# Keeping the diagonal score block instead of transposing it, in the second layer of a two-layer graph kernel

## Chip, cores and metric

The kernel runs on one core of one Trainium2 chip. The metric is device time in microseconds (us), the median of three runs. A profile is one further execution of the same program with the hardware profiler on. Engines: PE is TensorE, DVE VectorE, ACT ScalarE, POOL GpSimd, SP SyncE, whose queue issues loads and stores.

## What is computed

```python
h = jnp.maximum(_layernorm(x), 0.0)
x = x + first_layer(h, adj)             # not touched by the change
h = jnp.maximum(_layernorm(x), 0.0)
# second layer, N = 2048 nodes, D = 256
node_att = softmax(h @ node_w, axis=0)
g = h @ edge_w
e = g @ g.T                             # symmetric
e = jnp.where(adj > 0, e, NEG_BIG)      # adj is not symmetric
edge_att = softmax(e, axis=1)
x = x + adj * (node_att * edge_att) @ (h @ weight) + bias
```

## The kernel before

The second layer works on 16 rows of blocks, a block being 128 x 128 nodes; "row i" means block row i. Everything is in float32, split for PE into a high and a low part (`_hi`, `_lo`), so that each product is three matmuls.

Row i computes the scores of blocks i to 15 alone (`score_half`, at most two halves of eight blocks, line 320). These scores serve twice. As *own* blocks of row i, they get row i's mask (`masked_half`, DVE, L1050, which also yields the row's maximum), are exponentiated (`exp_own`, ACT, L686), turned by PE (`transpose_quarter`, L1467, four blocks a quarter, PSUM banks 4 and 5 in turn), and evacuated from PSUM by ACT (`transposed_hi`, L693) and DVE (`transposed_lo`, L1114) into `pt_hi` and `pt_lo`. As *kept* blocks of the later rows k > i they need no turning, because the scores are symmetric: `keep_half` (DVE) adds the transposed mask and writes them to `kept`. For the second half that is one instruction (L1063), for the first one instruction a block (L1068). When row k comes, `kept_minus_max` (DVE, L1124) subtracts the row maximum, which PE has spread over the partitions (`spread_maximum`, L1457), in chunks of four blocks; `kept_exp` and `kept_hi` (ACT, L701, L708) and POOL's subtraction (L469) follow.

So row i has i kept blocks and 16 - i own ones, the diagonal block among the own ones. `quarter_products` (PE, L1483 to L1485) multiplies the 16 blocks, four at a time, with the values; a quarter waits for the low parts of the kept blocks and of the own blocks in it. `finish_row` (DVE) scales and adds, and SP stores the row.

DVE also keeps the running maxima of kept columns: `first_maxima` (L1076) for rows up to 7, `column_maxima` (L1088) for later ones; PE turns them (`column_maximum`, L1452). The order of each engine is written out by hand in one loop over i, with n = i + 1: in iteration i PE issues row n's scores, row i's transpositions, row i's products, and the spread of row n's maximum after one or two quarters; DVE finishes an earlier row, masks row n, evacuates row i, keeps row n's strip, subtracts the maximum from row n's kept blocks, updates the column maxima. The semaphores order the engines.

SP loads the masks, and the transposed masks' strips, in two buffers `mask_t0` (seven blocks) and `mask_t1` (eight). A strip's load waits until the strip before it in its buffer has been kept; ACT then scales it (`make_mask_t`, L659).

Of the kernel before, what the change touches and what calls it, by code (L numbers as in the profile page):

```python
# [16 lines left out]
def build_two_graph_blocks(nc: bass.Bass, x, adj, adj_t, W_sa, a_sa, W_gcnb, b_gcnb, Wa, ba, Wb, bb,  # L17
# [6 lines left out]
    P = 128  # L24
# [3 lines left out]
    GT = 4  # L28
# [17 lines left out]
    with ctx:  # L46
# [13 lines left out]
        bias_bc = sb("bias_bc", [P, D])  # L60
# [4 lines left out]
        with early, l0:  # L65
# [7 lines left out]
            ab_hi = sb("ab_hi", [P, NT, 2, DE], f32r, l0)  # L73
            ab_lo = sb("ab_lo", [P, NT, 2, DE], f32r, l0)
            adj_ring = sb("adj_ring", [P, NT, GN], f32r, l0)
            e_hi = sb("e_hi", [P, ER, 2, GN], f32r, l0)
            e_lo = sb("e_lo", [P, ER, 2, GN], f32r, l0)
            sl_bc = sb("sl_bc", [P, N], f32, l0)
# [12 lines left out]
            coef_a = sb("coef_a", [P, GT], f32, l0)  # L91

# [15 lines left out]
        kept = sb("kept", [P, NT - HALF, NT - 1, P])  # L108
# [22 lines left out]
        o_sb = sb("o_sb", [P, 2, D])  # L131
# [67 lines left out]
        kexp_ready, khi_ready, klo_ready = sem("kexp_ready"), sem("khi_ready"), sem("klo_ready")  # L199
        cmr_ready = sem("cmr_ready")  # L200
# [67 lines left out]

        def kept_span(i, h):
            return max(i + 1, h * HALF), (h + 1) * HALF  # L270
# [6 lines left out]
        def kept_column(i, j0, j1):  # L277

            if i >= HALF:
                return kept[:, i - HALF, j0:j1, :]  # L280
            at = NT - 1 - i
            return kept[:, HALF - 1 - i, at + j0:at + j1, :]
# [4 lines left out]
        def strip_turn(i, h):  # L287

            strips = [(n, g) for n in range(NT - 1) for g in range(2) if kept_span(n, g)[0] < kept_span(n, g)[1]]
            return [u for u in strips if strip_slot(*u) == strip_slot(i, h)].index((i, h))  # L290

        def strip_before(i, h):

            strips = [(n, g) for n in range(NT - 1) for g in range(2) if kept_span(n, g)[0] < kept_span(n, g)[1]]
            return [u for u in strips if strip_slot(*u) == strip_slot(i, h)][strip_turn(i, h) - 1]

        def kept_chunk(i, q):
            return 4 * q, min(4 * q + 4, i)

        def chunk_count(i, q):  # L300
            return sum((n + 3) // 4 for n in range(i)) + q + 1

        def own_quarters(i):
            return range(i // 4, 4)

        def own_quarter_count(i, q):
            return sum(len(own_quarters(n)) for n in range(i)) + q - i // 4 + 1
# [20 lines left out]
        def _(sp):  # L328
# [9 lines left out]
            sp.dma_start(bias_bc[:, :], bias.partition_broadcast(P)).then_inc(vec_loaded, 16)  # L338
# [62 lines left out]
        def _(pool):  # L401
# [45 lines left out]
            nc.gpsimd.tensor_scalar(bias_bc[:, :], bias_bc[:, :], 0.5, None, ALU.add).then_inc(xbias_ready, 1)  # L447
# [12 lines left out]
            for g in range(NG):  # L460

                xs = x_sb[:, g * GT:(g + 1) * GT, :]
                nc.gpsimd.tensor_tensor(xs, xs, bias_bc[:, :].unsqueeze(1).broadcast_to([P, GT, D]), ALU.add
                                        ).then_inc(xbias_ready, 1)
            for i in range(1, NT):
                for q in range((i + 3) // 4):
# [7 lines left out]
        def _(act):  # L474
# [206 lines left out]
            def exp_own(i):  # L681

                act.wait_ge(nmax_ready, i + 1)
                for k0, k1 in ((0, HALF), (HALF, NT)) if i == 0 else ((i, NT),):
                    w = em[:, i % 2, k0 * P:k1 * P]
                    nc.scalar.activation(w, w, ACT.Exp, bias=neg_max[:, i % 2:i % 2 + 1]).then_inc(p_ready, 1)  # L686

            def transposed_hi(i, q):

                j0 = max(4 * q, i)  # L690
# [26 lines left out]
            for i in range(NT):  # L717
                n = i + 1
                quarters = list(own_quarters(i))
                chunks = (n + 3) // 4 if n < NT else 0  # L720
                if i > 0:
                    kept_hi(i, (i + 3) // 4 - 1)
# [24 lines left out]
        def _(dve):  # L747
# [324 lines left out]
            def first_maxima(i):  # L1072

                if 2 <= i < HALF:
                    dve.wait_ge(kept_ready, kept_count(i - 1, 0))
                    nc.vector.tensor_reduce(first_max[:, :], kept_column(i, 0, i).rearrange("p j n -> p n j"), AX.X,  # L1076
                                            ALU.max).then_inc(first_ready, 1)

            def column_maxima(j):

                if 1 <= j < NT - 1:
                    k0, k1 = kept_span(j, 1)
                    k0, k1 = k0 - HALF, k1 - HALF
# [25 lines left out]
            def transposed_lo(i, q):  # L1109

                j0 = max(4 * q, i)
# [6 lines left out]

            def kept_minus_max(i, q):
# [3 lines left out]
                dve.wait_ge(mbc_done, i)  # L1123
                nc.vector.tensor_tensor(w, w, ps[:, row_bank(i), 0:P].unsqueeze(1).broadcast_to([P, j1 - j0, P]),  # L1124
                                        ALU.add).then_inc(sub_ready, 1)

            def finish_row(i):
# [9 lines left out]
                dve.wait_ge(xbias_ready, 2 + i // GT)  # L1137
# [24 lines left out]
            for i in range(NT):  # L1162
                n = i + 1
                quarters = list(own_quarters(i))
                chunks = (n + 3) // 4 if n < NT else 0
# [33 lines left out]
        def _(pe):  # L1199
# [238 lines left out]
            def column_maximum(i):  # L1438
# [4 lines left out]
                elif i < HALF:  # L1443
                    pe.wait_ge(first_ready, i - 1)
                    found = first_max[:, :]
# [4 lines left out]
                if before > 0:  # L1450
                    pe.wait_ge(sub_ready, chunk_count(before, (before + 3) // 4 - 1))
# [8 lines left out]
            def transpose_quarter(i, q):  # L1460
# [4 lines left out]
                for j in range(max(4 * q, i), 4 * q + 4):  # L1465
# [5 lines left out]
            def quarter_products(i, q):  # L1471
# [27 lines left out]
            for i in range(NT):  # L1499
# [15 lines left out]
                else:  # L1515
# [6 lines left out]
                    pe.wait_ge(p_ready, i + 2)  # L1522
# [31 lines left out]
```

## Time and profile before

| | |
|---|---|
| three runs | 380.06, 381.08, 381.47 us; median 381.08 |
| the profiled execution | 380.6 us |
| its span, first to last instruction | 378.9 us |
| granted TensorE clock, mean | 1.000 |
| PE / DVE / ACT / POOL busy | 98% / 83% / 70% / 22% of the span |
| second layer's rows | from about 216 us to the end |

Times in the rows below are us from the start of the span. A busy share is an average over stages; a record of PE includes the pipeline's delay, so records of neighbours overlap. The idle time ahead of an instruction stands in brackets with what ended it ("issue" where the profile shows nothing).

### The profile page before, as it was taken

What the parts mean: (1) busy time and instruction counts of PE and PEld (TensorE: products, weight loads), DVE (VectorE), ACT (ScalarE), POOL (GpSimd) and SP (SyncE); (2) the same over time, 40 slices, a digit from 0 to 9 for tenths busy, and PEclk for the clock granted to TensorE, in tenths of its full rate; (3) what the DMA queues carried; (4) which work ended last, traced back from release to release, by engine and by line L of the source; (5) the groups of instructions that cost most, each with busy time, mean ns of one, the idle gap of its engine ahead of it and who ended that gap; (6) DMA issues with size and microseconds to landing.
All of it is one profiled execution on the core that took longest, in us unless ns stands there. A gap on an engine that the chain in (4) does not pass through costs nothing.

```text
span 378.9 us, 7615 instructions
## 1 busy us (share of the span) xinstructions
PE 372.3 (98%) x2885; PEld 357.3 (94%) x2885; DVE 313.2 (83%) x636; ACT 264.3 (70%) x416; POOL 83.9 (22%) x92
## 2 busy tenths in 40 slices
PE   7999999999999999999999999999999999999996
PEld 3999999999999999999988989999999999999996
DVE  5985899988998799879799779868999976766762
ACT  5875988886968697868266667656567766666771
POOL 4640000010001005000103700011211222345563
PEclk9999999999999999999999999999999999999999
DMA  7963255433344343000070056444345432312001
GB/s 237 286 181 104 80 143 166 143 111 112 112 112 111 111 111 112 0 0 2 0 248 18 2 152 203 146 147 123 108 138 150 151 93 78 80 51 55 16 17 42
DMA packets 21710, 40.26 MB, mean 106 GB/s; under 512 B 2072, under 2 KB 9008, under 8 KB 21680
## 3 DMA queue, kind: packets, MB, share of 16 engines
q1 hardware_dynamic: 12936, 22.82, 19.5%
q0 software_dynamic: 8448, 16.78, 15.3%
q8 instruction: 18, 0.29, 0.3%
q10 hardware_dynamic: 296, 0.27, 0.2%
q14 instruction: 12, 0.10, 0.1%
HBM read 37.76 MB, written 2.10 MB: 105 GB/s over the span
## 4 chain that ended last, share of the span: by engine, by line
PE 92%; DMA 3%; DVE 2%; issue 1%; ACT 1%; SPq 0%
PE ps L320 16%; PE ps L1368 8%; PE ps L1354 8%; PE ps L1353 8%; PE ps L1370 8%; PE ps L1369 8%; PE ps L1483 8%; PE ps L1485 8%; PE ps L1484 8%; PE ps L1467 3%; PE ps L1277 2%; PE ps L1288 2%; PE ps L1285 2%; DMA mask_t<-in_adj_t_dram 1%; DMA x_sb<-in_x_dram 1%
## 5 line engine op out<-in xcount | busy, mean ns | idle before, releaser
L1483 PE MATMUL ps<-s_hi,pt_hi 128*128 128x258 f32 x256 | 75.2, 294 | 0.1
L1368 PE MATMUL ps<-ab_hi,e_hi 128*128 128x258 f32 x256 | 72.4, 283 | 0.0
L1485 PE MATMUL ps<-s_hi,pt_lo 128*128 128x258 f32 x256 | 72.2, 282 | 0.0
L1369 PE MATMUL ps<-ab_lo,e_hi 128*128 128x256 f32 x256 | 72.1, 282 | 0.0
L1370 PE MATMUL ps<-ab_hi,e_lo 128*128 128x258 f32 x256 | 72.1, 281 | 0.0
L1484 PE MATMUL ps<-s_lo,pt_hi 128*128 128x256 f32 x256 | 71.9, 281 | 0.0
L469 POOL TENSOR_TENSOR pt_lo<-kept,pt_hi 128x512 fp32r<-128x512 f32 (+3 forms) x36 | 43.6, 1238 | 114.0 <-ACT pt_hi L708 114.0
L1353 PE MATMUL ps<-ab_hi,adj_ring 128*128 128x258 f32 x256 | 61.9, 282 | 0.0
L1354 PE MATMUL ps<-ab_lo,adj_ring 128*128 128x258 f32 x256 | 61.8, 282 | 0.0
L1484 PEld LDWEIGHTS ps<-s_lo,pt_hi 128*128 128x128 f32 x256 | 48.6, 190 | 0.0
L1370 PEld LDWEIGHTS ps<-ab_hi,e_lo 128*128 128x128 f32 x256 | 48.6, 190 | 0.0
L1483 PEld LDWEIGHTS ps<-s_hi,pt_hi 128*128 128x128 f32 x256 | 48.3, 189 | 0.3 <-DVE pt_lo L1114 0.3
L1369 PEld LDWEIGHTS ps<-ab_lo,e_hi 128*128 128x128 f32 x256 | 48.6, 190 | 0.0
L1353 PEld LDWEIGHTS ps<-ab_hi,adj_ring 128*128 128x128 f32 x256 | 48.4, 189 | 0.0
L1354 PEld LDWEIGHTS ps<-ab_lo,adj_ring 128*128 128x128 f32 x256 | 48.4, 189 | 0.0
L1485 PEld LDWEIGHTS ps<-s_hi,pt_lo 128*128 128x128 f32 x256 | 48.3, 189 | 0.0
L1368 PEld LDWEIGHTS ps<-ab_hi,e_hi 128*128 128x128 f32 x256 | 48.3, 189 | 0.0
L579 ACT ACTIVATE ew<-ew 128x1024 f32<-128x1024 f32 x32 | 34.0, 1063 | 13.9 <-DVE ew L889 13.5
L889 DVE SCALAR_TENSOR_TENSOR ew<-ew 128x1024 f32<-128x1024 f32 x32 | 39.2, 1224 | 4.3 <-ACT ew L572 2.6
L572 ACT ACTIVATE ew<-sl_bc,s_right 128x512 f32<-128x512 f32 (+1 forms) x64 | 42.3, 711 | 0.1
L1050 DVE CUSTOM_DVE_ANT_0 em<-ps,mask 128x1024 f32<-128x1024 f32 (+7 forms) x24 | 21.8, 908 | 24.4 <-issue 24.1
L693 ACT CAST pt_hi<-ps 128x512 fp32r<-128x512 f32 (+3 forms) x40 | 20.0, 523 | 31.1 <-PE ps L1467 30.9
(161 smaller groups left out, 821.6 us busy)
## 6 DMA issues: line engine op xcount, KB each, us to landing
adj_ring<-in_adj_t_dram POOLq DMA_DIRECT2D x16, 1024.0 KB, 5.6
mask<-in_adj_dram SPq DMA_DIRECT2D x10, 512.0 KB, 4.0
mask_t<-in_adj_t_dram SPq DMA_DIRECT2D x8, 512.0 KB, 3.8
out_dram<-o_sb SPq DMA_DIRECT2D x16, 128.0 KB, 1.7
x_sb<-in_x_dram SPq DMA_DIRECT2D x2, 512.0 KB, 6.6
mask_t<-in_adj_t_dram SPq DMA_DIRECT2D x2, 448.0 KB, 6.1
mask<-in_adj_dram SPq DMA_DIRECT2D x2, 448.0 KB, 6.0
sl_bc<-sl_dram SPq DMA_DIRECT2D x1, 768.0 KB, 4.1
```

Source lines behind the costliest of these rows:

```text
L320: last = nc.tensor.matmul(pe_out, a(k), b(k), start=(n == 0 and k == 0), stop=(n == 2 and k == KD - 1))
L469: nc.gpsimd.tensor_tensor(pt_lo[:, j0:j1, :], kept_column(i, j0, j1), pt_hi[:, j0:j1, :].bitcast(f32), ALU.subtract).then_inc(klo_ready, 1)
L572: last = nc.scalar.activation(ew[:, p % EW, h, :], sl_bc[:, bass.ds(b * GN, GN)], ACT.Identity, bias=s_right[:, 2 * p + h:2 * p + h + 1])
L889: nc.vector.scalar_tensor_tensor(out=w, in0=w, scalar=SLOPE, in1=w, op0=ALU.mult, op1=ALU.max).then_inc(ew_z, 1)
L1353: nc.tensor.matmul(ps[:, 4 + t, 0:DX], lhs, ab_hi[:, j, 1, 0:DX], start=(j == 0), stop=False)
L1354: last = nc.tensor.matmul(ps[:, 4 + t, 0:DX], lhs, ab_lo[:, j, 1, 0:DX], start=False, stop=(j == NT - 1))
L1368: nc.tensor.matmul(ps[:, t, 0:DX], hi, ab_hi[:, j, 0, 0:DX], start=(j == 0), stop=False)
L1369: nc.tensor.matmul(ps[:, t, 0:D], hi, ab_lo[:, j, 0, 0:D], start=False, stop=False)
L1370: last = nc.tensor.matmul(ps[:, t, 0:DX], lo, ab_hi[:, j, 0, 0:DX], start=False, stop=(j == NT - 1))
L1483: nc.tensor.matmul(o[:, 0:DX], pt_hi[:, j, :], s_hi[:, j, :], start=(j == 0), stop=False)
L1484: nc.tensor.matmul(o[:, 0:D], pt_hi[:, j, :], s_lo[:, j, :], start=False, stop=False)
L1485: last = nc.tensor.matmul(o[:, 0:DX], pt_lo[:, j, :], s_hi[:, j, :], start=False, stop=(j == NT - 1))
```

## The change

The diagonal block of every row but 0 and 7 becomes a kept block. Row i then has i + 1 kept blocks, and 15 - i to be turned (`kept_blocks`, `own_from`). The row's maximum still comes from the masked own half, which keeps the diagonal. So for these rows one transposition, one block of the own exponential and one block of evacuation go; one block of the transposed mask (load, scaling), of keeping, of subtraction and of the kept exponential, high and low part come. Rows 4, 8 and 12 get one more chunk; rows 3, 11 and 15 one own quarter less.

The last chunk of rows 8 to 15 has its low part from DVE (`last_chunk_lo`) instead of POOL. `kept_minus_max` waits for the row's strip to be kept. Row 15 has a strip of its own. To make room, `kept` grows from 15 to 17 blocks a slot, `first_max` lies in a spare one, `mask_t0` holds eight blocks, `bias_bc` lies in one half of the output buffer `o_sb`, and some tensors of the first layer are declared in another order.

```diff
-        bias_bc = sb("bias_bc", [P, D])
+        o_sb = sb("o_sb", [P, 2, D])
+        bias_bc = o_sb[:, 1, :]
...
-        kept = sb("kept", [P, NT - HALF, NT - 1, P])
+        kept = sb("kept", [P, NT - HALF, NT + 1, P])
...
-        first_max = sb("first_max", [P, P])
+        first_max = kept[:, NT - HALF - 1, NT, :]
...
-        mask_t0 = sb("mask_t0", [P, HALF - 1, P])
+        mask_t0 = sb("mask_t0", [P, HALF, P])
...
+        def kept_blocks(i):
+            return i + 1 if i not in (0, HALF - 1) else i
+
+        def own_from(i):
+            return kept_blocks(i)
+
         def kept_span(i, h):
-            return max(i + 1, h * HALF), (h + 1) * HALF
+            return max(kept_from(i), h * HALF), (h + 1) * HALF
+
+        def kept_from(i):
+            return i if kept_blocks(i) > i else i + 1
...
         def kept_chunk(i, q):
-            return 4 * q, min(4 * q + 4, i)
+            return 4 * q, min(4 * q + 4, kept_blocks(i))
+
+        def chunks_of(i):
+            return (kept_blocks(i) + 3) // 4 if i < NT else 0
+
+        def pool_chunks(i):
+            return chunks_of(i) - (i >= HALF)
...
         def own_quarters(i):
-            return range(i // 4, 4)
+            return range(own_from(i) // 4, 4)
...
             for i in range(1, NT):
-                for q in range((i + 3) // 4):
+                for q in range(pool_chunks(i)):
...
             def exp_own(i):
...
-                for k0, k1 in ((0, HALF), (HALF, NT)) if i == 0 else ((i, NT),):
...
+                    for k0, k1 in ((0, HALF), (HALF, NT)) if i == 0 else ((own_from(i), NT),):
...
             def transposed_lo(i, q):
 
-                j0 = max(4 * q, i)
+                j0 = max(4 * q, own_from(i))
...
+            def last_chunk_lo(i):
+
+                q = chunks_of(i) - 1
+                j0, j1 = kept_chunk(i, q)
+                dve.wait_ge(khi_ready, chunk_count(i, q))
+                nc.vector.tensor_tensor(pt_lo[:, j0:j1, :], kept_column(i, j0, j1),
+                                        pt_hi[:, j0:j1, :].bitcast(f32), ALU.subtract).then_inc(last_lo_ready, 1)
+
             def kept_minus_max(i, q):
...
                 dve.wait_ge(mbc_done, i)
+                dve.wait_ge(kept_ready, kept_count(i, 1))
...
-                dve.wait_ge(xbias_ready, 2 + i // GT)
+                dve.wait_ge(xbias_ready, 2 if i == 0 else 1 + NG)
...
                 for q in quarters[2:] if n < HALF else quarters[1:] if n == HALF else quarters:
                     transposed_lo(i, q)
+                if i >= HALF:
+                    last_chunk_lo(i)
                 if n < NT:
                     keep_half(n, 1)
...
-                for j in range(max(4 * q, i), 4 * q + 4):
+                for j in range(max(4 * q, own_from(i)), 4 * q + 4):
...
-                if 4 * q < i:
-                    pe.wait_ge(klo_ready, chunk_count(i, q))
-                if 4 * q + 4 > i:
+                if q < pool_chunks(i):
+                    pe.wait_ge(klo_ready, pool_count(i, q))
+                elif 4 * q < kept_blocks(i):
+                    pe.wait_ge(last_lo_ready, i - HALF + 1)
+                if 4 * q + 4 > own_from(i):
                     pe.wait_ge(ptlo_ready, own_quarter_count(i, q))
```

## Rows read from the trace of the kernel before

**Rows 1.** The page: busy time of each engine, share of the span, instructions.

```profile
PE 372.3 (98%) x2885; PEld 357.3 (94%) x2885; DVE 313.2 (83%) x636; ACT 264.3 (70%) x416; POOL 83.9 (22%) x92
```

**Rows 2.** What PE waited for, 200 to 379 us: total, times, longest.

```profile
PE ps L1452 <- DVE kept L1068: 0.2, 1, 0.2
```

**Rows 3.** The chain that ended last: start, us, what; rows 0, 5, 6, 7.

```profile
224.75 5.65 DMA mask_t<-in_adj_t_dram
...
287.64 0.44 PE ps L1467 x4
...
290.94 0.11 PE ps L1457
...
298.08 0.44 PE ps L1467 x4
...
307.33 0.87 PE ps L1467 x8
```

**Rows 4.** Busy time by stretch: length, engines, granted clock, DMA share, GB/s.

```profile
222.00:224.00 2.00, 1.84 (x11) 1.66 (x11) 1.93 (x6) 0.38 (x1) 0.00 (x0) 1.00 1.00 325
...
283.00:294.00 11.00, 11.00 (x85) 10.43 (x84) 10.72 (x22) 6.87 (x12) 2.96 (x3) 1.00 0.51 152
294.00:304.00 10.00, 10.00 (x76) 9.47 (x76) 9.75 (x20) 8.15 (x12) 2.42 (x3) 1.00 0.51 156
304.00:313.90 9.90, 9.90 (x76) 9.37 (x75) 7.72 (x16) 6.13 (x11) 2.28 (x3) 1.00 0.39 98
```

**Rows 5.** Groups by line and shape, 255 to 380 us: busy, mean ns of one.

```profile
L469 POOL TENSOR_TENSOR pt_lo<-kept,pt_hi 128x512 fp32r<-128x512 f32 x24 | 31.4, 1332 | 71.7 <-ACT pt_hi L708 71.7
L1124 DVE TENSOR_TENSOR kept<-kept,ps 128x512 f32<-128x512 f32 x24 | 15.3, 679 | 0.7 <-PE ps L1457 0.5
...
L1467 PE MATMUL ps<-ident,em 128*128 128x128 f32 x91 | 12.9, 273 | 0.0
...
L1124 DVE TENSOR_TENSOR kept<-kept,ps 128x384 f32<-128x384 f32 x4 | 2.2, 544 | 0.0
```

**Rows 6.** DVE's timeline, rows 3 to 7: start, us, instruction, [idle before].

```profile
251.33 0.88 DVE L1068 TENSOR_TENSOR kept<-ps,mask_t 128x128 f32<-128x128 f32 x4
...
277.04 1.22 DVE L1050 CUSTOM_DVE_ANT_0 em<-ps,mask 128x1024 f32<-128x1024 f32 x1 [0.60 <-issue]
...
286.40 1.14 DVE L1114 TENSOR_TENSOR pt_lo<-ps,pt_hi 128x384 fp32r<-128x384 f32 x2
287.69 1.22 DVE L1050 CUSTOM_DVE_ANT_0 em<-ps,mask 128x1024 f32<-128x1024 f32 x1
...
293.86 1.95 DVE L1088 TENSOR_TENSOR col_max<-col_max,kept 128x1024 f32<-128x1024 f32 x1
...
297.08 1.01 DVE L1114 TENSOR_TENSOR pt_lo<-ps,pt_hi 128x256 fp32r<-128x256 f32 x2
298.13 1.22 DVE L1050 CUSTOM_DVE_ANT_0 em<-ps,mask 128x1024 f32<-128x1024 f32 x1
...
302.71 1.22 DVE L1088 TENSOR_TENSOR col_max<-col_max,kept 128x1024 f32<-128x1024 f32 x1
```

**Rows 7.** POOL's timeline: rows 6, 14 and 15.

```profile
293.44 2.97 POOL L469 TENSOR_TENSOR pt_lo<-kept,pt_hi 128x512 fp32r<-128x512 f32 x2 [8.04 <-ACT pt_hi L708]
...
361.43 4.51 POOL L469 TENSOR_TENSOR pt_lo<-kept,pt_hi 128x512 fp32r<-128x512 f32 x4 [2.69 <-ACT pt_hi L708]
368.25 4.77 POOL L469 TENSOR_TENSOR pt_lo<-kept,pt_hi 128x512 fp32r<-128x512 f32 x4 [2.31 <-ACT pt_hi L708]
```

**Rows 8.** DVE's timeline in row 14's iteration.

```profile
364.77 0.41 DVE L1114 TENSOR_TENSOR pt_lo<-ps,pt_hi 128x256 fp32r<-128x256 f32 x1
365.71 2.35 DVE L1124 TENSOR_TENSOR kept<-kept,ps 128x512 f32<-128x512 f32 x4 [0.53 <-PE ps L1457]
```

**Rows 9.** PE's timeline: row 15's first product.

```profile
369.82 0.36 PE L1483 MATMUL ps<-s_hi,pt_hi 128*128 128x258 f32 x1
```

**Rows 10.** ACT's timeline: row 1's second strip.

```profile
230.42 1.06 ACT L659 ACTIVATE mask_t<-mask_t 128x1024 f32<-128x1024 f32 x1 [1.96 <-DMA mask_t<-in_adj_t_dram]
```

More of the change, by code:

```diff
@@ L91, in build_two_graph_blocks @@
             coef_a = sb("coef_a", [P, GT], f32, l0)
+            ab_hi = sb("ab_hi", [P, NT, 2, DE], f32r, l0)
+            ab_lo = sb("ab_lo", [P, NT, 2, DE], f32r, l0)
+            adj_ring = sb("adj_ring", [P, NT, GN], f32r, l0)
+            e_hi = sb("e_hi", [P, ER, 2, GN], f32r, l0)
+            e_lo = sb("e_lo", [P, ER, 2, GN], f32r, l0)
+            sl_bc = sb("sl_bc", [P, N], f32, l0)
             yb, ya = z_sb[:, 0, :, :], z_sb[:, 2, :, :]
@@ L130, in build_two_graph_blocks @@
         row_coef = sb("row_coef", [P, 2])
-        o_sb = sb("o_sb", [P, 2, D])
         v_sb = sb("v_sb", [P, NT])
@@ L280, in kept_column @@
                 return kept[:, i - HALF, j0:j1, :]
-            at = NT - 1 - i
+            at = NT - i
             return kept[:, HALF - 1 - i, at + j0:at + j1, :]
@@ L287, in strip_turn, with pool_count @@
         def strip_turn(i, h):
-            strips = [(n, g) for n in range(NT - 1) for g in range(2) if kept_span(n, g)[0] < kept_span(n, g)[1]]
+            strips = [(n, g) for n in range(NT) for g in range(2) if kept_span(n, g)[0] < kept_span(n, g)[1]]
             return [u for u in strips if strip_slot(*u) == strip_slot(i, h)].index((i, h))
         def strip_before(i, h):
-            strips = [(n, g) for n in range(NT - 1) for g in range(2) if kept_span(n, g)[0] < kept_span(n, g)[1]]
+            strips = [(n, g) for n in range(NT) for g in range(2) if kept_span(n, g)[0] < kept_span(n, g)[1]]
             return [u for u in strips if strip_slot(*u) == strip_slot(i, h)][strip_turn(i, h) - 1]
         def kept_chunk(i, q):
-            return 4 * q, min(4 * q + 4, i)
+            return 4 * q, min(4 * q + 4, kept_blocks(i))
[3 more added lines that the diff above has]
+            return chunks_of(i) - (i >= HALF)
+        def pool_count(i, q):
+            return sum(pool_chunks(n) for n in range(i)) + q + 1
         def chunk_count(i, q):
-            return sum((n + 3) // 4 for n in range(i)) + q + 1
+            return sum(chunks_of(n) for n in range(i)) + q + 1
         def own_quarters(i):
-            return range(i // 4, 4)
+            return range(own_from(i) // 4, 4)
         def own_quarter_count(i, q):
-            return sum(len(own_quarters(n)) for n in range(i)) + q - i // 4 + 1
+            return sum(len(own_quarters(n)) for n in range(i)) + q - own_from(i) // 4 + 1
         def row_bank(i):
@@ L337, in _ @@
             sp.dma_start(bgc_bc[:, :], b_gcnb.partition_broadcast(P)).then_inc(vec_loaded, 16)
-            sp.dma_start(bias_bc[:, :], bias.partition_broadcast(P)).then_inc(vec_loaded, 16)
+            sp.dma_start(bias_bc, bias.partition_broadcast(P)).then_inc(vec_loaded, 16)
             sp.dma_start(gate_bias[:, 0:1], ba.partition_broadcast(P)).then_inc(vec_loaded, 16)
@@ L719, in _ @@
                 quarters = list(own_quarters(i))
-                chunks = (n + 3) // 4 if n < NT else 0
+                chunks = chunks_of(n)
                 if i > 0:
-                    kept_hi(i, (i + 3) // 4 - 1)
+                    kept_hi(i, chunks_of(i) - 1)
                 if 1 < n < HALF:
@@ L1164, in _ @@
                 quarters = list(own_quarters(i))
-                chunks = (n + 3) // 4 if n < NT else 0
+                chunks = chunks_of(n)
                 if 0 < i < HALF:
@@ L1444, in column_maximum @@
                     pe.wait_ge(first_ready, i - 1)
-                    found = first_max[:, :]
+                    found = first_max
                 else:
@@ L1450, in column_maximum @@
                 if before > 0:
-                    pe.wait_ge(sub_ready, chunk_count(before, (before + 3) // 4 - 1))
+                    pe.wait_ge(sub_ready, chunk_count(before, chunks_of(before) - 1))
                 nc.tensor.transpose(ps[:, row_bank(i), 0:P], found, ident[:, :]).then_inc(colt_done, 1)
@@ L1521, in _ @@
                         score_half(n, 1)
-                    pe.wait_ge(p_ready, i + 2)
+                    if quarters:
+                        pe.wait_ge(p_ready, i + 2)
                     for q in quarters[1:] if n == HALF else quarters:
```

25 lines of the change are left out of this document (10 added, 15 removed).

## Prediction

> **What bounds the kernel now.** I read the page first: TensorE (PE) is busy for 372.3 of 378.9 us [rows 1]. Then the list of what PE waits for: behind 200 us it names one wait for another engine, 0.2 us [rows 2]. The table by stretches says the same of the rows that the change touches: PE is busy in all of each stretch, at a granted clock of 1.00, which is the upper level, 2.4 GHz [rows 4]. So in the second layer the time is the sum of what PE issues, and the chain that ended last gives its price: eight transpositions of own blocks advance it by 0.87 us, 0.109 us each [rows 3].
>
> The same table shows the second thing. VectorE (DVE) is busy for 10.72 of 11.00 and 9.75 of 10.00 us while rows 5 and 6 are multiplied, and has room again after that (7.72 of 9.90) [rows 4]. DVE's timeline shows how close that is. A visible pause precedes row 5's second masked half (0.60 us); row 6's starts at 287.69, right behind work that ended at 286.40 + 1.14 = 287.54; row 7's at 298.13 behind 297.08 + 1.01 = 298.09 [rows 6]. DVE runs level with PE there and holds it up nowhere yet.
>
> **The change part by part.** *Transpositions.* Each of the 14 rows other than 0 and 7 turns one block less, and PE has nothing to hide behind: 14 x 0.109 = 1.53 us less. This is the whole gain. Row 15 then turns nothing at all. One transposition's own record lasts 0.273 us [rows 5], but the records overlap: eight in 0.87 us [rows 3]. The Trainium skill ("TensorE: Matmul & The Clock Gate", Part 4: PE-mode transpose) gives about 275 ns in a kernel's context; the trace agrees as to one record and not as to the spacing, and by 275 ns the gain would be 3.85 us, an estimate from that page.
>
> *ScalarE.* One block less to exponentiate and evacuate in the own part, one more in the kept part and in the transposed mask. It is busy for 6.87 of 11.00 us and 8.15 of 10.00 [rows 4]: hidden, cost nothing. If that room went, its exponentials would be late for the next row's transpositions.
>
> *DVE, rows 1 to 7.* For rows 1 to 6 the first half keeps one block more, a separate instruction: four take 0.88 us [rows 6], so +0.20 with their overlap. Evacuating the low part loses one block and subtracting the maximum gains one. The first is 0.13 (1.14 against 1.01 for a pair one block shorter [rows 6]), the second 0.679 - 0.544 = 0.135 [rows 5]: they cancel, but for row 4, whose fifth block opens a chunk of its own (+0.07 more). The subtraction now waits for the strip before it; instructions without a wait overlap by some 0.09 us, as in that pair of 1.01 (about 0.42 + 0.68), so I take +0.10. Queued behind it are all later subtractions, the column maxima and the previous row's finish. Per row: +0.30, while PE gets 0.109 quicker.
>
> Now the pauses. Before row 5's second half: 0.60 - 0.37 - 0.11 = 0.12 left. Before row 6's: 0.15 - 0.30 - 0.11, so DVE is 0.26 late there. What is late next is the evacuation of row 6's first transposed quarter, for which PE's third quarter waits, as the two share a PSUM bank. Before, it ended at 297.08 + 1.01 - 0.60 (the second instruction's part) = 297.49, and PE turned that quarter at 298.08 [rows 3, 6]: 0.59 to spare. After: 0.26 + 0.10 late, against 0.59 - 0.11: 0.12 to spare. That would just fit, were it not for GpSimd (POOL).
>
> *The port of DVE and POOL.* The column maximum over 1024 elements took 1.22 us in row 7 but 1.95 in row 6, where POOL's subtraction had begun at 293.44, before its start at 293.86 [rows 6, 7]. So this instruction, both of whose inputs lie in SBUF, waits for a running one of POOL, up to 1.33 us [rows 5]. The Trainium skill ("SBUF — State Buffer", Who interferes with whom) says this: such an instruction and a GpSimd one that reads SBUF exclude each other for the whole instruction, whichever starts first. The trace agrees (1.95 against 1.22 us); by this rule the low part moved to DVE (both inputs in SBUF) can be held too, which speaks against the move and would make the term of row 14 below 0.4 us. The change lengthens POOL's second piece in rows 5 and 6, and shifts both engines. More waiting costs between nothing and one POOL instruction, 1.33 less the 0.12 to spare: 0 to 1.2 us over rows 5 and 6 together, since what PE loses in one row is room in the next. I take half a POOL instruction, 0.66 - 0.12: **0.5 us**.
>
> *DVE, rows 8 to 15.* The last chunk's low part moves from POOL to DVE: 1 to 4 blocks, under 0.68 us [rows 5], where DVE has 9.90 - 7.72 = 2.2 us of room in a row [rows 4]. The quarter that needs it comes third or fourth, and two quarters take 2.86 us (from 287.64 + 0.44 to the spread at 290.94 [rows 3]). Hidden, except in row 14. Before, DVE waited 0.53 us there for PE to spread row 15's maximum, and began subtracting at 365.71 [rows 8]. Now row 14's evacuation is 0.13 shorter, but three blocks of low part (about 0.46 net of overlap), row 15's new strip (0.19) and the wait (0.10) stand ahead: +0.62, against 0.53 less the 0.11 that PE is earlier: 0.2 late. From there the chain goes through ScalarE and POOL, whose first piece for row 15 began at 368.25 and took 1.33; PE's first product of that row came at 369.82 [rows 7, 9], so 0.24 was to spare, 0.13 once row 15's transposition is gone. Loss 0.07; if the low part must first wait for POOL's third piece of row 14 (to about 361.43 + 3 x 1.33 = 365.4, against a wish to start at 365.05), 0.4. I take **0.2**, bounds 0 and 0.4. Fewer pieces for POOL (three, not four) help nothing else: its last ones were not late.
>
> *The masks' loads.* Row 1's first strip is 64 KB longer, and stands ahead of row 1's second strip on SyncE's queue. ScalarE already sat 1.96 us for that one, and its evacuation of row 0's last quarters is queued behind [rows 10]; the chain that ended last runs through that load [rows 3]. When row 1's first strip moved, the DMA engines were full, at 325 GB/s [rows 4]: 64 KB are **0.2 us**, nothing if they fall into a gap. Later strips have room: no other load is waited for. Row 15's strip is a new load; SyncE's wait for its buffer (row 13's strip kept) ends before the next wait in its queue (row 11's output), as DVE does the first ahead of the second in one iteration. The aliased buffers (bias in the output buffer, the maximum in a spare slot) wait for work that was done before row 1 ends: nothing.
>
> **Sum.** -1.53 + 0.5 + 0.2 + 0.2 = -0.63 us. The profiled execution took 380.6 us, so 380.0; it was 0.5 below the median of 381.08. On the median: 381.08 - 0.63, **380.4 us**. Best case of the terms -1.53 (379.5), worst -1.53 + 1.2 + 0.4 + 0.2 = +0.3 (381.4). The three runs before lie 1.4 us apart; about 0.5% (1.9 us) is what a measurement of this kernel can tell from no change.
>
> **Rivals.** *A, the whole gain.* DVE and POOL fall out of each other's way and all waits stay hidden: 379.5 us. For it: the computed room at row 6 is positive without the port. Against it: 97% busy.
>
> *B, slower: DVE becomes the bound.* The port costs a whole POOL instruction in each of the iterations that prepare rows 5, 6 and 7. It decides from the point where the lateness at row 6's third quarter exceeds its 0.12 by more than the 1.53 gained. Price: 3 x 1.33 - 0.12 = 3.9, so, other terms left out, -1.53 + 3.9 = +2.3: 383.4. Against it: the first such wait already stands in the time before (1.95 us), and a late DVE also starts POOL later, as POOL's input comes through it.
>
> *C, transpositions cost what their record lasts.* 14 x 0.273 = 3.8: 377.3. Against it: the spacing in the chain.
>
> *D, the change moves nothing:* DVE's lateness gives back exactly what the transpositions save, 381.1; it is the upper part of my forecast's own range.
>
> **Chances.** Forecast with D (380.0 to 381.4): 0.52. A: 0.28. B in any degree (381.4 to 383.5): 0.15, a third of it above 383.0. C: 0.03; 0.02 for what I don't see. Range 379.3 to 381.8: from A less 0.2 for the spread of a median, to the worst sum and 0.4 of B; it leaves out C and most of B. Faster by over 0.5% (below 379.2) is C and a sixth of A, 0.08; slower (above 383.0) 0.06; the rest, 0.86, within.
>
> **What would show it.** The table by groups should count 122 transpositions, not 136, still with 0.109 us between them. On DVE the pause before row 5's second half should shrink to some 0.1 us; row 6's third quarter of transpositions should show PE waiting for the evacuation (0.1 to 0.7 us). Column maxima that last longer than 1.22 us beside a POOL instruction show the port. A short gap of PE ahead of row 15's first product, and a slightly longer one in row 0, show the other two terms. I am wrong if PE stays without gaps (then A), or if DVE falls behind from row to row (then B).

## The result and the profile after

The changed kernel takes 382.9 us (median of six runs, 382.54 to 383.73) against 381.07 us for the kernel before (six runs beside it, 379.67 to 381.47): a ratio of 1.0064, interval 1.0054 to 1.0074. The ratio is not the quotient of the two medians, which is 1.0048. The changed kernel is slower, by well under 1%, and the time lies outside the range of 379.3 to 381.8 us. The profiled execution took 382.54 us, its span 380.8 us, at a granted clock of 0.999, which is the upper level (2.4 GHz) as before; the clock is not part of the answer.

The lines have moved: what was L1050 is L1070 (`masked_half`), L1088 is L1107 (`column_maxima`), L1114 is L1133 (`transposed_lo`), L1124 is L1152 (`kept_minus_max`), L1452 is L1482, L1467 is L1497, L1483 to L1485 are L1515 to L1517, and POOL's L469 is L488. `keep_half`, L1063 and L1068, is now L1083 and L1088. New is L1143 (`last_chunk_lo`). Two lines of `finish_row` are named for the first time here: L1162 (L1134 before), the row coefficient, a product of one element a partition, and L1168, which scales the row's output with it and so frees its PSUM bank. In the experiments the lines lie a few further on or back.

The page of the kernel after, busy time by engine (against [rows 1]) and the chain that ended last, by engine:

```profile
PE 373.0 (98%) x2871; PEld 355.8 (93%) x2871; DVE 330.9 (87%) x651; ACT 265.4 (70%) x419; POOL 81.2 (21%) x87
...
PE 68%; DVE 19%; issue 8%; DMA 3%; ACT 1%; SPq 0%; DVEq 0%
```

PE issues 14 instructions less than in [rows 1], as it should. But DVE is busy for 17.7 us more, and holds 19% of the chain that ended last. The groups of instructions, behind 216 us, confirm the 122 transpositions, eight of which still advance the chain by 0.87 us, and already name a wait ahead of them:

```profile
L1497 PE MATMUL ps<-ident,em 128*128 128x128 f32 x122 | 17.2, 273 | 0.5 <-DVE pt_lo L1133 0.5
```

What PE waited for, 200 to 381 us: total, times, longest. Against [rows 2] one wait for another engine has become five (the gap at L339 lies ahead of the rows, and the kernel before has it too):

```profile
PE ps L1515 <- DVE o_sb L1168: 0.9, 1, 0.9
PE ps L339 <- issue: 0.5, 1, 0.5
PE ps L1497 <- DVE pt_lo L1133: 0.5, 2, 0.2
PE ps L1515 <- DVE pt_lo L1133: 0.3, 1, 0.3
PE ps L1482 <- DVE col_max L1107: 0.2, 1, 0.2
PE ps L1482 <- DVE kept L1088: 0.2, 1, 0.2
```

Busy time by stretch in the rows behind row 8, with the columns of [rows 4]; DVE is the third:

```profile
323.70:332.60 8.90, 8.90 (x69) 8.46 (x69) 7.97 (x18) 5.84 (x12) 2.56 (x3) 1.00 0.28 77
341.20:349.00 7.80, 7.80 (x64) 7.49 (x62) 7.55 (x18) 5.47 (x11) 2.80 (x3) 1.00 0.21 50
363.60:370.50 6.90, 6.83 (x59) 6.64 (x57) 6.65 (x17) 4.14 (x10) 3.64 (x4) 1.00 0.07 21
```

Where I had counted on 2.2 us of DVE's room in a row, 0.25 us is left in the second and the third of these stretches. The reason is not the added work alone. The source view of the coefficient's line gives the shortest, the median and the longest of its 16 instructions in ns, first before, then after:

```profile
L1134 DVE TENSOR_TENSOR row_coef<-row_rsum,row_flag x16: 159/162/1052, 236.2 to 376.0; 128x1 f32<-128x1 f32 x16
```

```profile
L1162 DVE TENSOR_TENSOR row_coef<-row_rsum,row_flag x16: 159/1048/1256, 236.4 to 377.9; 128x1 f32<-128x1 f32 x16
```

An instruction that needs 0.16 us alone now mostly lasts over 1 us. Which engine it waits for is seen in the timeline. Before, DVE and PE at row 8's column maximum, and DVE and POOL in the iteration of row 8:

```profile
312.55 1.08 DVE L1088 TENSOR_TENSOR col_max<-col_max,kept 128x896 f32<-128x896 f32 x1
...
313.89 0.27 PE L1452 MATMUL ps<-ident,col_max 128*128 128x128 f32 x1
...
322.81 0.16 DVE L1134 TENSOR_TENSOR row_coef<-row_rsum,row_flag 128x1 f32<-128x1 f32 x1
322.89 1.30 POOL L469 TENSOR_TENSOR pt_lo<-kept,pt_hi 128x512 fp32r<-128x512 f32 x1 [6.47 <-ACT pt_hi L708]
```

After, the same places:

```profile
311.70 1.48 DVE L1152 TENSOR_TENSOR kept<-kept,ps 128x512 f32<-128x512 f32 x3
313.11 1.08 DVE L1107 TENSOR_TENSOR col_max<-col_max,kept 128x896 f32<-128x896 f32 x1
314.24 0.33 PE L1482 MATMUL ps<-ident,col_max 128*128 128x128 f32 x1 [0.17 <-DVE col_max L1107]
...
323.69 2.54 POOL L488 TENSOR_TENSOR pt_lo<-kept,pt_hi 128x512 fp32r<-128x512 f32 x2 [6.91 <-ACT pt_hi L728]
323.76 1.25 DVE L1162 TENSOR_TENSOR row_coef<-row_rsum,row_flag 128x1 f32<-128x1 f32 x1
```

Two things the reader should take from these lines. Before, the coefficient started 0.08 us ahead of POOL (0.01 to 0.08 in the iterations of rows 8 to 14) and lasted 0.16; after, it starts 0.07 behind POOL and lasts 1.25, until POOL's first piece is through. And before, row 8's column maximum ended at 312.55 + 1.08 = 313.63, only 0.26 us ahead of PE's use of it at 313.89; after, it ends at 314.19 and PE waits.

Rows 5 and 6 are where the prediction had put a stall. The coefficient and PE's third quarter of transpositions while row 6 is prepared, before:

```profile
295.92 0.50 DVE L1134 TENSOR_TENSOR row_coef<-row_rsum,row_flag 128x1 f32<-128x1 f32 x1
...
297.92 0.60 PE L1467 MATMUL ps<-ident,em 128*128 128x128 f32 x4
```

DVE, POOL and PE at the same place after (against [rows 6, 7] too):

```profile
293.51 3.25 POOL L488 TENSOR_TENSOR pt_lo<-kept,pt_hi 128x512 fp32r<-128x512 f32 x2 [8.20 <-ACT pt_hi L728]
293.94 1.93 DVE L1107 TENSOR_TENSOR col_max<-col_max,kept 128x1024 f32<-128x1024 f32 x1
...
295.99 0.78 DVE L1162 TENSOR_TENSOR row_coef<-row_rsum,row_flag 128x1 f32<-128x1 f32 x1
...
297.43 0.89 DVE L1133 TENSOR_TENSOR pt_lo<-ps,pt_hi 128x128 fp32r<-128x128 f32 x2
297.86 0.63 PE L1497 MATMUL ps<-ident,em 128*128 128x128 f32 x4 [0.23 <-DVE pt_lo L1133]
```

The column maximum is held as long as before (1.93 against 1.95 in [rows 6]). The coefficient, ahead of the evacuation for which PE waits, was held by POOL's second piece before as well, but for less: it lasts 0.78 where it lasted 0.50. It is 0.28 us longer, as POOL's two pieces are (3.25 against 2.97 in [rows 7]). In the preparation of row 5 it went from 0.23 to 0.51.

The end, row 14's iteration (against [rows 7 to 9]):

```profile
362.78 3.79 POOL L488 TENSOR_TENSOR pt_lo<-kept,pt_hi 128x512 fp32r<-128x512 f32 x3 [3.25 <-ACT pt_hi L728]
...
365.58 1.40 DVE L1143 TENSOR_TENSOR pt_lo<-kept,pt_hi 128x384 fp32r<-128x384 f32 x1
366.91 0.28 DVE L1083 TENSOR_TENSOR kept<-ps,mask_t 128x128 f32<-128x128 f32 x1
367.29 2.48 DVE L1152 TENSOR_TENSOR kept<-kept,ps 128x512 f32<-128x512 f32 x4
...
369.88 1.25 DVE L1162 TENSOR_TENSOR row_coef<-row_rsum,row_flag 128x1 f32<-128x1 f32 x1
371.16 0.48 DVE L1168 SCALAR_TENSOR_TENSOR o_sb<-ps,row_coef,x_sb 128x256 f32<-128x256 f32 x1
371.70 0.39 PE L1515 MATMUL ps<-s_hi,pt_hi 128*128 128x258 f32 x1 [0.92 <-DVE o_sb L1168]
```

The low part of three blocks, 0.55 us where nothing stands in its way (row 10), ends 0.41 us behind the end of POOL's third piece (362.78 + 3.79 = 366.57; 365.58 + 1.40 = 366.98): it waited for POOL. The subtraction for row 15 starts at 367.29, in [rows 8] at 365.71. Behind it the coefficient waits for POOL once more; only then does the output leave the PSUM bank into which PE writes row 15.

**Loss by stretch.** PE's timeline gives the start of each row's first product. I count it from row 1's, because what lies ahead varies between executions (row 0's first product comes at 228.79 to 230.19 us in the twelve traces, and row 1's 12.45 to 12.92 us behind it). From that distance I subtract the same distance of before, and I add 0.109 us for each transposition removed in between. What is left is the time lost. For after, the distance from row 1 is 0.38 us less at row 4; it then grows by 0.69 to row 7, by 0.40 to row 11, by 0.36 to row 14 and by 1.09 to row 15; with 3, 2, 4, 3 and 1 transpositions given back that is:

| kernel (profiled execution) | rows 2-4 | 5-7 | 8-11 | 12-14 | 15 |
|---|---|---|---|---|---|
| after | -0.05 | 0.91 | 0.84 | 0.69 | 1.20 |
| e4: diagonal kept in rows 8 to 15 alone | 0.02 | 0.06 | 0.85 | 0.70 | 1.20 |
| e1: coefficient from PSUM | -0.05 | 0.10 | 0.82 | 0.26 | 1.19 |
| e7: that, and column maxima earlier | -0.05 | 0.09 | 0.00 | 0.24 | 1.20 |
| e3: low part back on POOL | -0.05 | 0.94 | 0.49 | 0.02 | 0.40 |
| e10: that, and column maxima earlier | -0.05 | 0.96 | 0.01 | 0.02 | 0.40 |
| e5: e1 and e3 together | -0.05 | 0.10 | 0.50 | 0.01 | 0.09 |
| e8: e1, low part back on POOL in rows 13 to 15 | -0.05 | 0.09 | 0.84 | 0.01 | 0.09 |
| e6: e1, e3 and column maxima earlier | -0.05 | 0.09 | 0.02 | 0.02 | 0.09 |

After loses 3.59 us from row 1 on, and saves 13 x 0.109 = 1.42: +2.17. The experiments below are read in this table. The two edits of the kernel before (e2 and e9) come out at 0.00 in every column, so the distances repeat to about 0.01 us where nothing changes.

### The profile page after: what moved, and what is told of

The parts are those of the page before. It is cut to its first block, busy times and chain, and to the rows that moved or that the text cites. A ratio compares the mean times of both kernels' runs of the same rounds, so it can differ in the third digit from the quotient of the medians.

```text
span 380.8 us, 7643 instructions
## 1 busy us (share of the span) xinstructions
PE 373.0 (98%) x2871; PEld 355.8 (93%) x2871; DVE 330.9 (87%) x651; ACT 265.4 (70%) x419; POOL 81.2 (21%) x87
## 4 chain that ended last, share of the span: by engine, by line
PE 68%; DVE 19%; issue 8%; DMA 3%; ACT 1%; SPq 0%; DVEq 0%
PE ps L339 10%; PE ps L1398 8%; PE ps L1383 8%; PE ps L1384 8%; PE ps L1400 8%; PE ps L1399 8%; DVE kept L1152 3%; PE ps L1515 3%; DVE row_coef L1162 3%; PE ps L1517 3%; PE ps L1516 3%; DVE pt_lo L1133 3%; DVE kept L1083 2%; PE ps L1307 2%; PE ps L1318 2%
## 5 line engine op out<-in xcount | busy, mean ns | idle before, releaser
L1515 PE MATMUL ps<-s_hi,pt_hi 128*128 128x258 f32 x256 | 75.3, 294 | 1.3 <-DVE o_sb L1168 0.9
L1517 PE MATMUL ps<-s_hi,pt_lo 128*128 128x258 f32 x256 | 72.2, 282 | 0.0
L488 POOL TENSOR_TENSOR pt_lo<-kept,pt_hi 128x512 fp32r<-128x512 f32 (+3 forms) x31 | 40.9, 1340 | 117.7 <-ACT pt_hi L728 117.7
L1515 PEld LDWEIGHTS ps<-s_hi,pt_hi 128*128 128x128 f32 x256 | 48.3, 189 | 2.2 <-DVE o_sb L1168 1.5
L1517 PEld LDWEIGHTS ps<-s_hi,pt_lo 128*128 128x128 f32 x256 | 48.3, 189 | 0.0
L926 DVE TENSOR_TENSOR e_lo<-ew,e_hi 128x1024 fp32r<-128x1024 f32 x32 | 39.0, 1219 | 0.9 <-ACT e_hi L603 0.9
L920 DVE SCALAR_TENSOR_TENSOR ew<-ew,adj_ring 128x1024 f32<-128x1024 f32 x32 | 39.0, 1218 | 0.0
```

Source lines behind the costliest of these rows:

```text
L488: nc.gpsimd.tensor_tensor(pt_lo[:, j0:j1, :], kept_column(i, j0, j1), pt_hi[:, j0:j1, :].bitcast(f32), ALU.subtract).then_inc(klo_ready, 1)
L920: nc.vector.scalar_tensor_tensor(out=w, in0=w, scalar=F32_MAX, in1=adj_ring[:, 2 * p:2 * p + 2, :].bitcast(f32), op0=ALU.min, op1=ALU.mult ...
L1515: nc.tensor.matmul(o[:, 0:DX], pt_hi[:, j, :], s_hi[:, j, :], start=(j == 0), stop=False)
L1517: last = nc.tensor.matmul(o[:, 0:DX], pt_lo[:, j, :], s_hi[:, j, :], start=False, stop=(j == NT - 1))
```

## The experiments

The expectations name the theories by letters: in L the coefficient, locked out by POOL, is behind the loss, but for that of the column maxima of rows 8 to 10; in W it is DVE's added work alone; in M it is the low part that moved to DVE. Ratios are to the kernel before, timed beside each. It took 380.09 us beside e1 to e4, 380.87 beside e5 to e8 and 380.94 beside e9 and e10, against 381.07 in the result, so the times that an expectation names have to be read as ratios too.

**e1, the coefficient with one input in PSUM.** The reciprocal of the row's sum goes to a spare PSUM column, so that the product that follows reads only one of its inputs from SBUF. Nothing else changes.

```diff
-                nc.vector.reciprocal(row_rsum[:, s:s + 1], ps[:, 6 + s, D:D + 1]).then_inc(rr_ready, 1)
+                inv = ps[:, 6 + s, DX:DX + 1]
+                nc.vector.reciprocal(inv, ps[:, 6 + s, D:D + 1]).then_inc(rr_ready, 1)
...
-                nc.vector.tensor_tensor(row_coef[:, s:s + 1], row_rsum[:, s:s + 1], row_flag[:, i:i + 1], ALU.mult
+                nc.vector.tensor_tensor(row_coef[:, s:s + 1], inv, row_flag[:, i:i + 1], ALU.mult
```

> The changed kernel, but the reciprocal of the row sum is written to a spare PSUM column, so that the row coefficient's product has one input in PSUM and one in SBUF. Theory L (the coefficient now starts just behind POOL's subtraction instead of just ahead of it, waits for it 1.0 to 1.26 us in rows 6 to 13, and so the output that frees the accumulator bank is late for the first product of rows 12 to 15): coefficients last some 0.2 us everywhere, PE's gaps ahead of rows 12 to 15 (0.17, 0.11, 0.22 and 1.2 us over what was there before) go, those before rows 5, 6 (0.4 each) shrink and those of the column maxima (rows 8 to 10, 0.7 in sum) stay; time 381.0 us (380.5 to 381.5), ratio to before about 1.000. Theory W (the added work of DVE alone is the cause, the waits at the port only fill time in which it would have been late anyway): at most 0.4 us less than the change, 382.5 or more.

Measured: 381.05 us against 380.09, ratio 1.0032 (1.0021 to 1.0043). DVE's timeline while row 6 is prepared and in the iterations of rows 13 and 14, POOL's low parts for row 14, and PE's first product of row 15:

```profile
293.21 1.94 DVE L1107 TENSOR_TENSOR col_max<-col_max,kept 128x1024 f32<-128x1024 f32 x1
...
295.26 0.16 DVE L1163 TENSOR_TENSOR row_coef<-ps,row_flag 128x1 f32<-128x1 f32 x1
...
357.41 1.16 DVE L1143 TENSOR_TENSOR pt_lo<-kept,pt_hi 128x256 fp32r<-128x256 f32 x1
...
361.55 3.79 POOL L488 TENSOR_TENSOR pt_lo<-kept,pt_hi 128x512 fp32r<-128x512 f32 x3 [3.26 <-ACT pt_hi L728]
...
364.26 1.50 DVE L1143 TENSOR_TENSOR pt_lo<-kept,pt_hi 128x384 fp32r<-128x384 f32 x1
...
370.02 0.36 PE L1516 MATMUL ps<-s_hi,pt_hi 128*128 128x258 f32 x1 [0.95 <-POOL pt_lo L488]
```

The coefficient takes 0.16 us again, and the loss in rows 5 and 6 falls from 0.91 to 0.10, although the column maximum is still held for 1.94. So without the coefficient's hold there is next to no stall there. The edit takes away the whole hold, the 0.07 and 0.34 us of before with the 0.28 that each row got longer; how the stall divides between the longer hold and the work added ahead of it is not shown. Rows 8 to 11 lose as much as before, as L had it, but row 15 does too, and L had that gone: L falls as the whole cause. W falls as well: it allowed 0.4 us, and the ratio is lower by 0.0032, or 1.2 us. The excess over the kernel before is halved by the ratio; in the table 1.27 of the 3.59 us go.

**e2, the same in the kernel before**, to see whether the edit is worth something by itself.

> The kernel before, with the reciprocal in PSUM in the same way. In its trace only two of 16 coefficients waited (1.05 and 0.90 us), and nothing waited for them. Theory L: no difference, 381.1 us within 0.4, so that what the first run of this call wins is the change's own loss. Rival: the coefficient's place on DVE is worth something by itself, 380.5 or less.

Measured: 380.37 against 380.09, 1.0008 (0.9999 to 1.0017). The rival's 380.5 is reached in us alone, because the kernel before ran that much faster beside it; by the ratio the edit is worth nothing. The expectation was not right in all: in the kernel before not two but five coefficients lasted 0.50 us or more (1.05, 0.90, 0.69, 0.55, 0.50). PE waited for none of them.

**e3, the low part of the last chunk back on POOL**, the coefficient in SBUF.

```diff
         def pool_chunks(i):
-            return chunks_of(i) - (i >= HALF)
+            return chunks_of(i)
...
-                if i >= HALF:
-                    last_chunk_lo(i)
```

> The changed kernel, but the last chunk's low part of rows 8 to 15 stays on POOL. Theory M (the low part moved to DVE, 0.3 to 1.8 us an iteration, is what makes DVE late): the coefficients are ahead of POOL again, 380.6 us. Theory L: the wait for the strip and the longer subtraction alone keep the coefficient 0.3 us later than before, where it had 0.07 us to spare, so it still waits and the loss stays mostly: 382.3 us (381.7 to 382.9), with a small gain in rows 14 and 15 where the low part itself waited for POOL.

Measured: 380.7 against 380.09, 1.0017 (1.0007 to 1.0026). The time decides nothing. In us it is M's (380.6) and not L's (381.7 to 382.9); as ratios to 381.07 M's is 0.9988 and L's 1.0017 to 1.0048, so that the measured one lies at L's lower edge. The trace decides: from row 7 on the coefficients still last 1.19 to 1.25 us up to row 13, so they are not ahead of POOL again, and M's reason is wrong. But most of the loss of the late rows is gone with the lock still there, which is against L. Rows 12 to 14 lose 0.02 instead of 0.69, rows 8 to 11 0.49 instead of 0.84, row 15 0.40 instead of 1.20.

**e4, the diagonal kept in rows 8 to 15 alone**: does DVE bring its lateness along from rows 5 and 6?

```diff
-            return i + 1 if i not in (0, HALF - 1) else i
+            return i + 1 if i >= HALF else i
```

> Diagonal kept in rows 8 to 15 alone; rows 1 to 6 as before the change. From the starts of each row's products, rows 0 to 6 together lose 0.33 us in the change (0.2 in row 0, 0.86 in rows 5 and 6, against 0.66 gained less), rows 7 to 15 lose 1.9. If the two parts are separate: 382.7 us, coefficients of rows 7 to 13 still over 1 us long. If the lateness of rows 5 and 6 carries over and is what puts the coefficient behind POOL in rows 7 and later: 380.5 us, with coefficients of 0.16 us.

Measured: 382.49 against 380.09, 1.0060 (1.0047 to 1.0073). It does not: rows 5 and 6 lose nothing, the rest loses what it lost in after to 0.01 us, and the coefficients of rows 7 to 13 still last over 1 us (1.18 to 1.25). What rows 1 to 6 save and what rows 5 and 6 lose about cancel (1.0060 against 1.0064).

With L alone and M alone both short, I took three separate losses: the coefficient, the low part, and the column maxima of rows 8 to 10.

**e5, e1 and e3 together.**

> Both repairs together: the coefficient with one input in PSUM, and all low parts of kept chunks on POOL. From the starts of the rows' products: the first alone brought rows 1 to 7 to 0.57 us ahead of before and then lost 0.45 in rows 8 to 10 and 1.1 in row 15; the second alone lost 0.9 in rows 5 and 6 and only 0.26 in rows 8 to 10 and 0.3 in row 15. If the losses are separate (rows 5 and 6 the coefficient's wait, row 15 the low part's wait on DVE): 0.8 us under before (ratio 0.998, 0.9965 to 0.9995). If one cause lies behind both and each repair already took it away: no better than the better of the two, ratio 1.0017 or more.

Measured: 379.99 against 380.87, 0.9975 (0.9963 to 0.9987), as forecast for separate losses. What stays is the 0.50 of rows 8 to 11.

**e6, e5 with the column maxima of rows 8 to 10 ahead of the subtraction**, so that PE's next column maximum no longer waits for them.

```diff
+                if HALF <= n < 11:
+                    column_maxima(n)
                 for q in range(chunks):
                     kept_minus_max(n, q)
                 first_maxima(n + 1)
-                column_maxima(n)
+                if not (HALF <= n < 11):
+                    column_maxima(n)
```

> The same, and DVE updates the column maxima of rows 8, 9 and 10 ahead of subtracting the maximum from their kept chunks, which brings them forward by 1.4 to 1.7 us and the kept chunks back by about 1 us, where they had 1.9 us to spare. If the 0.3 to 0.45 us lost in rows 8 to 10 are PE's wait for these maxima: 0.4 us under the run without it, ratio 0.997 (0.9955 to 0.999). If it is the later kept chunks or the strips that PE waits for: no gain or a loss of up to 0.5 us.

Measured: 379.42 against 380.87, 0.9959 (0.9944 to 0.9974). This version beats both kernels, the one before by 0.4%. The page, busy time by engine, and what PE waited for, 200 to 381 us:

```profile
PE 372.7 (99%) x2871; PEld 357.4 (95%) x2871; DVE 313.8 (83%) x643; ACT 266.2 (70%) x419; POOL 87.8 (23%) x95
```

```profile
PE ps L339 <- issue: 0.5, 1, 0.5
PE ps L1484 <- DVE kept L1088: 0.2, 1, 0.2
```

DVE at row 8, the two now in the other order:

```profile
311.45 1.09 DVE L1107 TENSOR_TENSOR col_max<-col_max,kept 128x896 f32<-128x896 f32 x1
312.46 1.48 DVE L1152 TENSOR_TENSOR kept<-kept,ps 128x512 f32<-128x512 f32 x3
```

The column maximum ends 1.65 us earlier than in after (312.54 against 314.19; 1.46 counted from row 7's first product in each trace) and rows 8 to 11 lose 0.02. Of the waits that the change added none is left: the second line stood in [rows 2] already, and the first lies near 204 us, ahead of the rows, where the kernels before and after have a gap of 0.47 and 0.49 us too. DVE is busy for 313.8 us, against 313.2 in [rows 1].

**e7, e1 with the column maxima earlier**, the low part on DVE: which loss belongs to the low part?

> The changed kernel with the coefficient in PSUM and the early column maxima, low parts of the last chunks still on DVE. If row 15's 1.1 us are the low part's wait for POOL in row 14 (1.50 us instead of 0.55): it stays, and only the rows 8 to 10 improve: 0.5 us under the first run of before's call, ratio 1.002 (1.0005 to 1.0035). If row 15's loss came from the lateness of the rows before: it goes too, ratio 0.9985 or less.

Measured: 380.4 against 380.87, 0.9993 (0.998 to 1.0007). The ratio lies between the two forecasts; the trace decides: rows 8 to 11 lose nothing, row 15 still 1.20, so its loss does not come from the rows 8 to 11.

**e8, e1 with the low part on DVE in rows 8 to 12 alone.**

```diff
-            return chunks_of(i) - (i >= HALF)
+            return chunks_of(i) - (HALF <= i < 13)
...
-                if i >= HALF:
+                if HALF <= i < 13:
                     last_chunk_lo(i)
```

> The changed kernel with the coefficient in PSUM; the last chunk's low part is on DVE for rows 8 to 12 and on POOL for rows 13 to 15. If only the meeting of that instruction with POOL's own ones costs (they overlap in rows 13 to 15 alone: 1.16, 1.50 and 1.76 us long against 0.41, 0.55 and 0.68): row 15's 1.1 us go, ratio 1.000 (0.9985 to 1.001). If the mere work of the low part on DVE costs, rows 8 to 12 stay behind and half of the gain of the run with all on POOL is missing: ratio 1.0015 or more.

Measured: 380.31 against 380.87, 0.9990 (0.9979 to 1.0001). Row 15's loss is gone (0.09). So the low part does harm where it meets POOL's pieces, in rows 13 to 15, and in rows 9 and 10 by making the column maxima later (0.84 here against 0.50 in e5).

**e9, the kernel before with both repairs** (e2 and the earlier column maxima).

> The kernel before with the coefficient in PSUM and the early column maxima, that is, the repairs without the diagonal's change. In its trace PE waits for neither. If the 0.4% that the changed kernel wins with all repairs is the 14 transpositions: ratio 1.000 (0.9985 to 1.0015) here. If the repairs are worth something by themselves: 0.998 or less.

Measured: 380.64 against 380.94, 1.0002 (0.9987 to 1.0017). The repairs give the kernel before nothing; what e6 gains is the change's own.

**e10, e6 with the coefficient back in SBUF.**

> The changed kernel with all low parts of kept chunks on POOL and the early column maxima, but the row coefficient again with both inputs in SBUF. If its wait for POOL costs only in rows 5 and 6 (0.4 us each, where DVE has no pause) and is absorbed by DVE's pauses in rows 7 to 14 although it lasts over 1 us there too: 0.9 us over the run with all three repairs, ratio 0.998 (0.997 to 0.9995), and the starts of products 0.9 us behind that run from row 6 on, no more after. If it costs in the late rows too: ratio 1.000 or more.

Measured: 380.48 against 380.94, 0.9997 (0.9982 to 1.0012). The first line of what PE waited for, and the coefficient on DVE in the preparation of row 6 and in the iterations of rows 8 and 10:

```profile
PE ps L1498 <- DVE pt_lo L1133: 0.5, 2, 0.3
```

```profile
295.80 0.79 DVE L1162 TENSOR_TENSOR row_coef<-row_rsum,row_flag 128x1 f32<-128x1 f32 x1
...
322.95 0.16 DVE L1162 TENSOR_TENSOR row_coef<-row_rsum,row_flag 128x1 f32<-128x1 f32 x1
...
339.71 1.26 DVE L1162 TENSOR_TENSOR row_coef<-row_rsum,row_flag 128x1 f32<-128x1 f32 x1
```

The ratio lies between the two forecasts. The stall of rows 5 and 6 is back (0.96 against 0.09 in e6), and 0.3 in row 15. In the iterations of rows 8 and 9, where DVE now does the column maximum ahead of the subtraction that feeds POOL, the coefficient starts ahead of POOL again and is not held (0.16). In those of rows 10 to 14 it again lasts 1.20 to 1.26 us, and the products up to row 14 lose nothing by it. e3 against e5 says the same of all seven iterations (0.49 and 0.50 in rows 8 to 11, 0.02 and 0.01 in rows 12 to 14): up to row 14 the coefficient hurts there only beside the low part.

## Why the prediction was wrong

**The gain was right.** The 14 transpositions were put at 1.53 us. With all waits repaired (e6) the ratio gives 380.87 x (1 - 0.9959) = 1.56 us, interval 1.0 to 2.1 (the medians alone give 1.45), and e9 shows that none of it comes from the repairs. That the two numbers lie 0.03 apart is luck, with an interval so wide; the trace is the better witness. In e6's, rows 2 to 4 and 8 to 14 each gain 0.09 to 0.15 us against before, rows 5 and 6 together 0.12, row 15 0.02: 1.26 us from row 1 to row 15, of the 1.42 of 13 transpositions. Rival C (3.8 us, by the record's length) is out.

**Rows 5 and 6: right in place and way, too small.** PE's third quarter of transpositions waited for the evacuation of the first, held up through the port, as told; DVE's pause ahead of row 5's second half shrank to 0.15 us, where I had 0.12. The size was 0.5 us and measured 0.91. I had looked for the longer hold in the column maximum, which stayed at 1.93 us. It fell on the next instruction with two SBUF inputs, the coefficient, whose own hold before I had not looked at: 0.50 us grew to 0.78, and 0.23 to 0.51 for row 5. Without any hold of it the loss is smaller by 0.81 (e1) to 0.87 us (e10 against e6). The 0.12 to spare was too much as well. The chain's 298.08 is where the records ahead of the third quarter end; PE's timeline has the quarter start at 297.92. And where PE waits for the evacuation, after, it starts 0.15 us behind its end (297.71 to 297.86), which I had left out. With both, the 0.12 is 0.12 - 0.16 - 0.15 = -0.19, by the same sum a stall without any longer hold; with the coefficient's 0.28 it is 0.47, an estimate, and row 6 lost 0.45.

**The step that failed** is "*DVE, rows 8 to 15.* ... Hidden, except in row 14." I set the added work against the room of a whole row (2.2 us) and, but for row 14's subtraction, priced none of the instructions queued behind it. Three places decided:

1. *The column maxima of rows 8 to 10* had 0.26 us to spare before PE used them, at row 8. Row 8's strip is a block longer and the subtraction now waits for it (0.32 us more from the start of the one to the start of the other), its ninth kept block opens a third chunk of the subtraction (0.21 more), and from row 9 the low part stands ahead as well. Price 0.84 us (e7 against e1: 0.82; e6 against e5, without the low part: 0.48). The prediction counted one more chunk in rows 8 and 12 nowhere.
2. *The coefficient* ran 0.01 to 0.08 us ahead of POOL. A little more work ahead of it put it behind, and each time it then waited for POOL's first piece, over 1 us in rows 7 to 13. With the low part on DVE too, no room was left, and rows 12 to 14 came 0.69 us late; either repair alone brings that to 0.26 (e1, all of it in row 14, behind the held low part of row 13) or 0.02 (e3).
3. *Row 14's low part and row 15.* The chain from the low part through the strip and the subtraction to POOL was told, with a loss of 0.2 and at most 0.4. It was 1.20. The meeting was priced for row 14 alone, with POOL where it stood before. But row 13's low part was held first: e1's 1.16 us for two blocks, against 0.41 in row 9. That moved row 14's subtraction and so POOL: counted from row 0's first product (229.41 us before, 228.79 in e1), POOL started on row 14 at 361.55 - 228.79 = 132.76 against 361.43 - 229.41 = 132.02, 0.74 later. Row 14's low part then waited for that POOL (1.50 us; 0.55 free), and row 15's subtraction came at 366.06 - 228.79 = 137.27 against 365.71 - 229.41 = 136.30: 0.97 late, where I had 0.2. PE's first product of row 15 came 0.82 late by the same count, where the 0.26 that it was ahead at row 14 and row 15's own transposition should have made it 0.37 early: 1.19 in all. e8, without these meetings, loses 0.09. The coefficient alone, without the low part, costs 0.3 there (e3 0.40, e5 0.09).

Together these three are 0.84 + 0.69 + 1.20 = 2.73 us, where I had 0.2. With 0.4 more in rows 5 and 6 that makes 2.9 us; the forecast was short by 382.9 - 380.4 = 2.5 us on the medians, and by 2.9 in the traces, where the end of the products lies 2.25 us later from row 0's first product than before and I had 0.63 earlier.

**Row 0's load, 0.2 us, stays open.** From row 0's first product to row 1's it took 12.85, 12.68, 12.85 and 12.45 us in the four profiled kernels with the old loads, and 12.52 to 12.92 in the eight with the longer strip and one transposition less. The spread between executions is larger than the term.

**The rivals.** The time lies in B's band (381.4 to 383.5, chance 0.15). B was right in sign, and in that the port charges whole POOL pieces; it was told for the iterations of rows 5 to 7 and at 383.4 us, and most of the loss came in rows 8 to 15, in part without the port. The argument against it, that a late DVE also starts POOL later, was true but not by enough: in the iteration of row 8 POOL started 0.80 us later than before (323.69 against 322.89) and the coefficient 0.95 (323.76 against 322.81), since the longer third chunk of the subtraction stands between the two. A is what e6 reaches, but by edits, not by itself. D, an exact cancellation, holds only for rows 1 to 6 (e4).

## What to carry to other kernels

Where an engine that is not the bound gets new work, go through what is queued behind it, instruction by instruction, with what each had to spare: the 2.2 us of room in a row hid one instruction that had 0.26 us to spare and one that had 0.08. Small DVE instructions with two SBUF inputs that start just ahead of a POOL instruction are the first to look at; giving such an instruction one operand in PSUM took it from 1.25 back to 0.16 us. An added instruction that is held can also make the engine that holds it late, for which the next round's then waits longer, as from row 13 to row 14 here.

## What the runs showed of the hardware

A product of one element a partition (128 x 1) was held for all of POOL's piece (2.54 / 2 = 1.27 us): 1.25 us, against 0.16 us when it started 0.08 ahead or read one input from PSUM. The Trainium skill ("SBUF — State Buffer", Who interferes with whom) has this as a rule, an exclusive lock for DVE instructions with two SBUF inputs against GpSimd ones that read SBUF, and none for those with at most one outside the two-port modes; the traces agree, with 1.25 and 0.16 us. What I had not expected is that 0.15 us of difference in order (0.08 ahead to 0.07 behind) costs DVE 1.1 us, row after row, and that PE loses nothing by it up to row 14 where DVE does not have the low part to do as well (e3 against e5).
